# Attention stage of a macaron block: K features computed with tokens on the partitions, R in float16 parts

## The diff under test

Q and K leave PSUM as two float16 parts, scaled by 16 (64 x 1/4), in the space where the float32 copy lay. ScalarE writes the high part and the squares, both read from PSUM; VectorE writes the low part after them. R is scaled by 16 and split in two float16 parts once, before the stage. The product with R becomes three float16 products; the product of the squares stays float32, and its constant takes the scale of 1024, which the exponential divides out. For K, the token block is the stationary operand and R or the constant the moving one, so the result has tokens on the partitions: eight blocks of 128x128 with four products each. The exponential writes the K features straight to their buffer; the float32 buffer, the transposes and the copy are gone. ScalarE handles three of the four Q and K blocks before the high parts of the transposed output and the fourth behind them. TensorE's output products now wait for the Q features by a semaphore of their own.

```diff
         def in_arena(block, n):
             return arena[:, block * SEQ:(block + n) * SEQ].rearrange("p (k t) -> p k t", k=n)
 
-        qk = w_raw[:, :, :, :].rearrange("p w m d -> p (w m d)").rearrange("p (k t) -> p k t", k=2 * KD)
+        qk_hi, qk_lo = [v.rearrange("p (k t) -> p k t", k=2 * KD)
+                        for v in half_precision(w_raw[:, :, :, :].rearrange("p w m d -> p (w m d)"))]
         qk2 = in_arena(0, 2 * KD)
-        kf = in_arena(2 * KD, KD)
         o_tok = in_arena(3 * KD, KD).rearrange("p k t -> p (k t)")
 
 
...
             pool.tensor_copy(kv[:, :, P:P + NH],
                              same_head[:, :].rearrange("p (a h d) -> p a h d", a=1, d=HEAD_DIM)[:, :, :, 0]
                              .to_broadcast([P, KD, NH])).then_inc(s_const, 1)
-            pool.tensor_scalar(minus_half_head[:, :], same_head[:, :], -0.5, None, ALU.mult).then_inc(s_const, 1)
+            pool.tensor_scalar(minus_half_head[:, :], same_head[:, :], -0.5 * W_SCALE * R_SCALE, None, ALU.mult).then_inc(s_const, 1)
 
             def route_rstd(n, h, r):
                 at = route_mv(r)[:, :, 1:2]
...
             for i in range(4):
                 act.wait_ge(s_wT_pe, i + 1)
                 nc.scalar.activation(wT_hi[:, i, :, :].rearrange("p k d -> p (k d)"), ps[:, i, :], ACT.Copy,
-                                     scale=W_SCALE).then_inc(s_wT, 1)
+                                     scale=w_scale(i)).then_inc(s_wT, 1)
             act.wait_ge(s_wT_pe, 5)
             nc.scalar.mul(b1_cols[:, :], ps[:, 4, 0:E * FM], H_SCALE).then_inc(s_wT, 1)
             nc.scalar.mul(qk_bias[:, :], ps[:, 4, E * FM:E * FM + 2 * KD], QSCALE).then_inc(s_wT, 1)
+            nc.scalar.mul(qk_bias_up[:, :], ps[:, 4, E * FM:E * FM + 2 * KD], w_scale(0)).then_inc(s_wT, 1)
 
             def route_norm(n, h, r):
                 at = route_rows(r)
...
                     nc.scalar.activation(a_xn[:, j, :], x1[r % 2][:, j, :], ACT.Identity,
                                          scale=a_rs[:, j, 1:2], bias=a_rs[:, j, 0:1]).then_inc(s_axn, 1)
 
+            def heads_in(n, r, i):
+                c = QK_ORDER[i]
+                act.wait_ge(s_qkps, 2 * KD * n + i + 1)
+                if i == 0 and r >= 1:
+                    act.wait_ge(s_fps, 2 * KD * n)
+                nc.scalar.activation(qk_hi[:, c, :], ps[:, 4 + c, :], ACT.Identity,
+                                     bias=qk_bias_up[:, c:c + 1]).then_inc(s_qkhi, 1)
+                nc.scalar.activation(qk2[:, c, :], ps[:, 4 + c, :], ACT.Square, scale=1.0 / W_SCALE,
+                                     bias=qk_bias[:, c:c + 1]).then_inc(s_qk2, 1)
+
             def attend(n, h, r):
                 early, late, placed = r < NBAT, 1 <= r <= NBAT, r >= 2
                 if early:
...
                         nc.scalar.copy(a_xT_hi[:, k, :], ps[:, k, :]).then_inc(s_axhi, 1)
                 if placed:
                     route_exp(NBAT + n - 2, h, NBAT + r - 2)
+                if early:
+                    for i in range(3):
+                        heads_in(n, r, i)
                 if late:
                     act.wait_ge(s_otp, n)
                     if r >= 2:
...
                     for k in range(KD):
                         nc.scalar.copy(oT_hi[:, k, :], ps[:, k, :]).then_inc(s_ohi, 1)
                 if early:
-                    for i, c in enumerate(QK_ORDER):
-                        act.wait_ge(s_qk, 2 * KD * n + i + 1)
-                        if i == 0 and r >= 1:
-                            act.wait_ge(s_fps, 2 * KD * n)
-                        nc.scalar.activation(qk2[:, c, :], qk[:, c, :], ACT.Square).then_inc(s_qk2, 1)
+                    heads_in(n, r, 3)
                 if r < NBAT - 1:
                     norm(n + 1, h, r + 1)
                 if early:
...
                         act.wait_ge(s_fps, 2 * KD * n + c + 1)
                         if c == 0 and r >= 2:
                             act.wait_ge(s_ops, n - 1)
-                        nc.scalar.activation(qf[r % 2][:, c, :], ps[:, 4 + c, :], ACT.Exp).then_inc(s_f, 1)
+                        nc.scalar.activation(qf[r % 2][:, c, :], ps[:, 4 + c, :], ACT.Exp,
+                                             scale=1.0 / (W_SCALE * R_SCALE)).then_inc(s_f, 1)
                 if late:
                     route_norm(NBAT + n - 1, h, NBAT + r - 1)
                 if early:
-                    for c in range(KD):
-                        act.wait_ge(s_fps, 2 * KD * n + KD + c + 1)
-                        if c == 0 and r >= 1:
-                            act.wait_ge(s_ktps, n)
-                        nc.scalar.activation(kf[:, c, :], ps[:, 4 + KD + c, :], ACT.Exp).then_inc(s_f, 1)
+                    for i in range(2):
+                        act.wait_ge(s_fps, 2 * KD * n + KD + i + 1)
+                        if i == 0 and r >= 2:
+                            act.wait_ge(s_kvps, n - 1)
+                        nc.scalar.activation(kt[r % 2][:, 2 * i:2 * i + 2, :], tok_banks(6)[:, 2 * i:2 * i + 2, :],
+                                             ACT.Exp, scale=1.0 / (W_SCALE * R_SCALE)).then_inc(s_kt, 1)
                 if late:
                     route_evacuate(NBAT + n - 1, h, NBAT + r - 1)
-                if early:
-                    act.wait_ge(s_ktps, n + 1)
-                    if r >= 2:
-                        act.wait_ge(s_kvps, n - 1)
-                    nc.scalar.copy(kt[r % 2][:, :, :], tok_banks(6)).then_inc(s_kt, 1)
 
             norm(0, 0, 0)
             steps(act, 0, 3, NBAT - 1, NBAT + 2, attend)
...
                 if r == 0:
                     keep_warm(7, WARM_X1[1])
                 if late:
-                    pe.wait_ge(s_kt, b + 1)
+                    pe.wait_ge(s_kt, 2 * (b + 1))
                     pe.wait_ge(s_v, b + 1)
                     for m in range(KD):
                         mm = product(ps[:, 2, m * P:(m + 1) * P],
...
                     logits(NBAT + n - 2, h, NBAT + r - 2)
                 if late:
                     pe.wait_ge(s_kv, b + 1)
+                    pe.wait_ge(s_f, KD * (b + 1))
                     for bank, first, blocks in OUT_BANKS:
                         for g in range(first, first + blocks):
                             j, m = g // KD, g % KD
...
                 if early:
                     pe.wait_ge(s_axlo, KD * (n + 1))
                     if r >= 1:
-                        pe.wait_ge(s_kt, n)
+                        pe.wait_ge(s_kt, 2 * n)
                     for i, c in enumerate(QK_ORDER):
                         w, m = c // KD, c % KD
                         if c == 0 and late:
...
                         if j % 2 == 1:
                             mm.then_inc(s_yps, 1)
                 if early:
-                    for c in range(2 * KD):
+                    for c in range(KD):
                         if c == 0:
                             pe.wait_ge(s_qk, 2 * KD * (n + 1))
-                        nc.tensor.matmul(ps[:, 4 + c, :], r_heads[:, :], qk[:, c, :], start=True, stop=False)
-                        pe.wait_ge(s_qk2, 2 * KD * n + QK_ORDER.index(c) + 1)
-                        nc.tensor.matmul(ps[:, 4 + c, :], minus_half_head[:, :], qk2[:, c, :],
-                                         start=False, stop=True).then_inc(s_fps, 1)
+                            pe.wait_ge(s_qk2, 2 * KD * (n + 1))
+                        product(ps[:, 4 + c, :], [(r_hi[:, :], qk_hi[:, c, :]), (r_hi[:, :], qk_lo[:, c, :]),
+                                                  (r_lo[:, :], qk_hi[:, c, :]),
+                                                  (minus_half_head[:, :], qk2[:, c, :])]).then_inc(s_fps, 1)
+                    for j in range(NJ):
+                        for m in range(KD):
+                            c, at = KD + m, slice(j * P, (j + 1) * P)
+                            mm = product(tok_banks(6)[:, j, m * P:(m + 1) * P],
+                                         [(qk_hi[:, c, at], r_hi[:, :]), (qk_hi[:, c, at], r_lo[:, :]),
+                                          (qk_lo[:, c, at], r_hi[:, :]), (qk2[:, c, at], minus_half_head[:, :])])
+                        if j % 2 == 1:
+                            mm.then_inc(s_fps, 1)
                 if r == NBAT:
                     keep_warm(7, WARM_TAIL[2])
                 if late:
                     if early:
-                        pe.wait_ge(s_f, 2 * KD * n + KD)
+                        pe.wait_ge(s_f, KD * (n + 1))
                     rows_T(NBAT + b, h, NBAT + rb)
-                if early:
-                    pe.wait_ge(s_f, 2 * KD * (n + 1))
-                    for j in range(NJ):
-                        for m in range(KD):
-                            mm = nc.tensor.transpose(tok_banks(6)[:, j, m * P:(m + 1) * P],
-                                                     kf[:, m, j * P:(j + 1) * P], ident[:, :])
-                    mm.then_inc(s_ktps, 1)
 
             pe.wait_ge(s_const, N_CONST + 4)
```

(43 more changed lines are left out.)

## The program it belongs to

```python
# x: (8, 512, 256) float32; D = 256, 16 heads of 16
x = x + 0.5 * ffn(layernorm(x))     # top-1 routed, 8 experts, capacity 640
x = x + attention(layernorm(x))
x = x + 0.5 * ffn(layernorm(x))     # the same routed ffn again

def feature_map(x, R):              # R: (16, 16)
    x = x / sqrt(16)
    return exp(x @ R - 0.5 * sum(x * x, axis=-1, keepdims=True))

q, k, v = heads(x @ Wq.T + bq), heads(x @ Wk.T + bk), heads(x @ Wv.T + bv)
q_prime, k_prime = feature_map(q, R), feature_map(k, R)
kv = einsum('bhnd,bhne->bhde', k_prime, v)
z = 1.0 / (sum(q_prime, axis=-1) + 1e-08)
out = einsum('bhnd,bhde,bhn->bhne', q_prime, kv, z)
return merge(out) @ Wo.T + bo
```

## The kernel as it stood

| what | value |
|---|---|
| time, median of 3 runs | 817.54 us (816.84 to 819.61) |
| the profiled execution's own time | 819.71 us |
| its span | 818.0 us |
| busy, TensorE (PE) | 727.4 us (89%) |
| busy, VectorE (DVE) | 514.0 us (63%) |
| busy, ScalarE (ACT) | 368.7 us (45%) |
| busy, GpSimd (POOL) | 272.9 us (33%) |
| granted TensorE clock, mean | 0.954 of full speed |

### One profiled run, no edit

One profiled execution on the slowest core, in us unless ns is written; L12 is line 12 of the kernel. 1 busy time (PEld: TensorE's weight loads), 2 busy tenths in 40 slices (PEclk: granted clock), 3 DMA queues, 4 the chain that ended last, 5 costly groups with the idle time before them and its releaser, 6 DMA issues.

```text
span 818.0 us, 15457 instructions
## 1 busy us (share of the span) xinstructions
PE 727.4 (89%) x5695; PEld 544.5 (67%) x5695; DVE 514.0 (63%) x1174; ACT 368.7 (45%) x591; POOL 272.9 (33%) x245
## 2 busy tenths in 40 slices
PE   2457799999999999999999999987999999999993
PEld 2443588787777876466767676763687787777873
DVE  4890467767766763556668666743667767766751
ACT  3740446634743650433543354332545733744550
POOL 3377223451353343001232123224142352343232
PEclk9558799999999999999999999998999999999997
DMA  9972994342432003601220110101332331433000
GB/s 307 334 256 102 312 342 161 103 158 73 142 108 91 31 14 101 209 1 59 72 79 15 52 51 32 43 24 42 115 114 89 127 131 51 142 109 116 8 1 0
DMA packets 63657, 88.21 MB, mean 108 GB/s; under 512 B 5485, under 2 KB 56049, under 8 KB 63416
## 3 DMA queue, kind: packets, MB, share of 16 engines
q1 hardware_dynamic: 56696, 74.05, 27.6%
q0 software_dynamic: 6912, 13.51, 4.8%
HBM read 59.20 MB, written 38.04 MB: 119 GB/s over the span
## 4 chain that ended last, share of the span: by engine, by line
PE 57%; DVE 18%; issue 9%; POOL 7%; ACT 5%; DMA 3%; SPq 0%; POOLq 0%; DVEq 0%; ACTq 0%
PE ps L851 18%; PE ps L865 17%; PE ps L870 9%; PE ps L759 6%; POOL routed L526 4%; DVE w_lo L1164 3%; DVE xs L1149 2%; DVE r_st L1013 2%; DVE arena L1178 1%; PE ps L970 1%; PE ps L968 1%; ACT rows_first L731 1%; DVE arena L1276 1%; ACT r_xn_both L608 1%; ACT r_xn_both L664 1%
## 5 line engine op out<-in xcount | busy, mean ns | idle before, releaser
L664 ACT ACTIVATE arena<-ps,b_cols 128x640 f16<-128x640 f32 x128 | 101.8, 796 | 198.2 <-PE ps L851 114.9
L1178 DVE TENSOR_TENSOR arena<-r_xn_both,arena 128x640 f16<-128x640 f32 x128 | 123.4, 978 | 68.3 <-ACT r_xn_both L664 68.3
L851 PE MATMUL ps<-xT_hi,w_hi 128*128 128x320 f16 x512 | 111.3, 299 | 0.3 <-DVE xT_lo L1172 0.3
L851 PE MATMUL ps<-xT_hi,w_lo 128*128 128x320 f16 x512 | 111.3, 299 | 0.0
L851 PE MATMUL ps<-xT_lo,w_hi 128*128 128x320 f16 x512 | 111.3, 299 | 0.0
L664 ACT ACTIVATE r_xn_both<-ps,b_cols 128x640 f32<-128x640 f32 x128 | 101.2, 791 | 0.0
L865 PE MATMUL ps<-w_hi,arena 128*128 128x256 f16 x640 | 83.0, 273 | 15.6 <-DVE w_lo L1164 12.9
L551 POOL DMA_INDIRECT out_dram<-y_rows,y_idx x40 | 41.3, 1032 | 152.6 <-DVE y_rows L1193 129.5
L551 POOL DMA_INDIRECT x_rows<-y_rows,y_idx x40 | 41.1, 1028 | 153.1 <-DVE y_rows L1193 130.3
L541 POOL TENSOR_SCALAR w_hi<-w_sb 128x1024 f16<-128x1024 f32 x32 | 88.7, 2800 | 0.3
L1187 DVE SCALAR_TENSOR_TENSOR y_b<-ps,b_sb 128x256 f32<-128x256 f32 x80 | 33.9, 424 | 78.7 <-PE ps L870 78.7
(11 more groups left out here) (157 smaller groups left out, 1253.9 us busy)
## 6 DMA issues: line engine op xcount, KB each, us to landing
w_sb<-in_L_ffn_w_dram SPq DMA_DIRECT2D x32, 1024.0 KB, 6.1
routed<-filler SPq DMA_DIRECT2D x2, 5200.0 KB, 28.9
xe<-routed SPq DMA_DIRECT2D x14, 650.0 KB, 4.2
rows_first<-in_L_attn_x_dram SPq DMA_DIRECT2D x8, 512.0 KB, 8.0
out_dram<-rows SPq DMA_DIRECT2D x8, 512.0 KB, 3.1
x<-x_rows SPq DMA_DIRECT2D x7, 512.0 KB, 4.5
b_sb<-in_L_ffn_b_dram SPq DMA_DIRECT2D x1, 1024.0 KB, 14.1
xe<-routed SPq DMA_DIRECT2D x2, 390.0 KB, 3.6
```

What stands on the lines that cost most here:

```text
L664: nc.scalar.activation(dst.rearrange("p (a t) -> p a t", a=2), ps[:, b:b + 2, 0:HALF], ACT.Relu, scale=H_SCALE / W_SCALE, bias=b1_cols[:, ...
L851: mm = nc.tensor.matmul(ps[:, b + a, 0:HALF], w_part[:, k, m * P:(m + 1) * P], x_part[:, k, a * HALF:(a + 1) * HALF], start=(k == 0 and i ...
L1178: nc.vector.tensor_tensor(hT_lo[:, m, :], h_full[:, m % 2, :], hT_hi[:, m, :], ALU.subtract).then_inc(s_hlo, 1)
```

## Timing with the edit

Faster: a run takes 1.3% less time than it did.

The changed kernel took 807.61 us (median of 4 runs, 806.56 to 808.75); the kernel before took 818.12 us beside it (4 runs, 816.84 to 819.61). The ratio is 0.987, 95% interval 0.985 to 0.990, so about 10.5 us less.

The account below looks back on a forecast made before the run. The prediction took the path closing a batch, running through engines other than nearly always busy TensorE, as the bound. Gains of 4.2 us (six batches), 4 us (first two) and 1 us (last) made 9 us: 808.5 us, range 803 to 814.5.

Parts of the forecast that it names:

- The path, not TensorE's work: Attention stage, batch hand-over: the K features' transposes and copy go, 2.2 us, the larger part; TensorE's work shrinks only a little.
- What the path frees: Batch hand-over: of the 2.2 us of transposes and copy, about 1.6 us remain, as TensorE must still do other transposes.
- what VectorE takes back: KV product's mask: it follows the router's low parts and next statistics on VectorE, so kv waits about 1 us.
- The delay of the output rows: VectorE's low parts use its 1.29 us wait for GpSimd's scatters and rstd, pushing output rows 0.2 us at most.
- TensorE's own saving: Q and K feature products on TensorE: 6.9 us become 3.0 for Q and 3.4 for K, saving 0.5 us a batch.
- The first two batches: Attention stage, first two batches, which lack the GpSimd chain: 2 us gained in each, 4 us together.
- the rival: ScalarE's heads wait for the third projection; last low part delays V, norm shift, output rows 1 us+: about 822 us; slower 0.06.
- The last batches: Attention stage, later batches: 0.7 us for each of six under the GpSimd chain (4.2), and 1 us at the last.

## Review

### Why the prediction was right in direction and size, and where its terms were off

The change makes the K features directly with tokens on the partitions, so that the eight transposes and the copy behind them are gone; it also splits R, Q and K in float16 parts and moves a part of their work from VectorE to ScalarE. One event of each batch serves as a clock here: VectorE's mask of the KV product (K features times V), called the mask below, counted from the first batch to the eighth.

**The path, not TensorE's work, carries the gain: shown.** The prediction said that the transposes of the K features and the copy behind them (2.2 us a batch) were on the path that closes a batch, and that TensorE's shorter work was the small part. With the new layout alone, all products still float32, the kernel took 807.89 us, against 816.96 us before beside it and 807.61 us for the whole change. With the old layout and all the rest of the change it took 817.0 us, ratio 1.000. So the main cause of the 10.5 us is the layout: K features come out with tokens on the partitions, and eight transposes, a copy and two waits fall off the path. The float16 parts of R and ScalarE's part in Q and K bring nothing measurable: the kernel before took 818.12 us beside the whole change and 816.96 us beside the other runs, and by that much the 10.5 us and the 9.1 us of the layout alone differ.

The transposes are also work of TensorE, about 1.0 us a batch, so the gain could have been that work and not the path. Two runs speak against it. The kernel with the old layout spared TensorE 0.86 us a batch of products and gained nothing. The changed kernel, spared another 1.7 us a batch of products, stayed at 808.06 us, with 26.36 us from mask to mask in a steady batch where it had 26.35.

**What the path frees, and what VectorE takes back: shown, nearly as forecast.** The prediction had 1.6 us freed and about 1 us lost again, because the mask stands on VectorE behind the router's low parts and the next statistics. From VectorE's scaling of the router's rows to the KV product it took 458.22 - 452.73 = 5.49 us before and 449.30 - 445.45 = 3.85 us after, so 1.6 us were freed. These are the scalings in VectorE's timelines, before and after:

```profile
452.73 0.17 DVE L1036 SCALAR_TENSOR_TENSOR rows<-r_mv,rows 128x4 f32<-128x4 f32 x1 [1.41 <-POOL rows L510]
```

```profile
445.45 0.17 DVE L1054 SCALAR_TENSOR_TENSOR rows<-r_mv,rows 128x4 f32<-128x4 f32 x1 [1.40 <-POOL rows L519]
```

In the changed kernel the mask then starts 2.9 us after the product (449.30 to 452.24); before it was 433.05 - 430.95 = 2.1 us. So 0.8 us were lost. Where a steady batch was to gain 0.7 us, the masks show 0.96 to 0.99 us (27.34 to 26.35 us a batch). When the statistics ran in an earlier wait of VectorE, the time fell to 800.54 us, ratio 0.979 where the changed kernel has 0.987. So VectorE's stretch ahead of the mask held back the steady batches of the changed kernel, although TensorE's busy time in the stage, 196.84 of 205 us (333 to 538 us), looks like a bound. That the rest of the loop, through GpSimd and ScalarE, sets the remaining period is read from the chain of the trace; no run changed it.

**The delay of the output rows: nearly as forecast.** VectorE's low parts of Q and K were to fill its wait for GpSimd and to push the output rows by 0.2 us at most. In the changed kernel the rows start at 467.31 us, 0.43 us after GpSimd's last step ends (465.01 + 1.87); before it was 447.92, 0.33 us after 446.55 + 1.04. So it was 0.1 us. ScalarE got 13.9/8 = 1.7 us more a batch, where 1.3 us were forecast.

**TensorE's own saving: mis-sized.** The prediction took three small float16 products and one float32 square as 0.42 us a block of K, 3.4 us in all, and 0.5 us saved a batch. The timeline of the changed kernel has 0.445 us from block to block:

```profile
443.04 0.22 PE L775 MATMUL ps<-r_hi,w_raw 128*128 128x128 f16 x1
443.10 0.22 PE L775 MATMUL ps<-r_lo,w_raw 128*128 128x128 f16 x1
443.15 0.22 PE L775 MATMUL ps<-r_hi,w_raw 128*128 128x128 f16 x1
443.21 0.44 PE L775 MATMUL ps<-minus_half_head,arena 128*128 128x128 f32 x2
443.49 0.22 PE L775 MATMUL ps<-r_hi,w_raw 128*128 128x128 f16 x1
```

The float16 products start 0.055 us apart, as estimated by columns; the float32 one holds the engine for 0.28 us, where 0.26 us had been taken. In the kernel with the layout alone a block has two float32 products 0.22 us apart, 0.447 us (444.29 to 444.74). So splitting K in float16 parts saved nothing at 128 columns; all of the saving, 6.87 - 6.57 = 0.3 us a batch, lies in Q, where a block of 512 columns fell from 1.72 to 1.51 us. The Trainium skill, FP8 and Floating Point Precision, "TensorE Precision Notes", says that true float32 goes through the array in four passes. At 512 columns the rows agree (0.86 us against 0.22).

**The first two batches: 2 us each was forecast, 2.5 and 0.45 us came.** The first gained 2.5 us at equal clock, from the first Q/K product to the mask: 19.80 us before, 17.31 after. With the layout alone it was 349.12 - 331.34 = 17.78 us, with the old layout and the rest of the change 18.96: 2.0 us are the layout's, 0.8 us the shorter products', and both together give less than their sum.

For the second batch the prediction left two things out. It counted what VectorE takes back only in the later batches, but the same stretch stands here: the router's low parts begin at 370.56 us and the mask starts behind them and the statistics at 373.61, without a wait for TensorE. With the statistics moved into the earlier wait, the interval from the first to the second mask took 24.29 us instead of 25.36, so this cost 1.1 us. The other is the part of the change that it had priced as harmless: ScalarE takes the fourth block of Q and K behind the high parts of the output, VectorE's fourth low part follows it, and V and the output rows stand behind that. The chain of the changed kernel, start us, us, what:

```profile
357.43 0.59 ACT arena L725
358.02 0.59 ACT w_raw L702
358.61 0.59 ACT arena L704
...
359.95 0.95 DVE rows_first L1323
...
361.09 1.22 DVE rows_first L1328
...
362.38 1.20 DVE rows L1341 x2
```

This was the rival, the way in which the time could have ended on the other side. It is real in this batch: VectorE's scaling of the router's rows came 18.57 us after the first mask (348.25 to 366.82), and 17.88 us before the change and with the layout alone. But with the layout alone the second interval still was 25.49 us against 25.36, so this detour is not what keeps the gain small.

**The last batches gave more, and luck helped the sum.** The prediction had 0.7 us for each of the six later batches and 1 us at the last, 5.2 us together. The third to the eighth mask gained 7.5 us, the seventh 1.90 and the eighth 1.88 of them, and 0.39 us was lost again behind the eighth: 7.1 us. At the seventh and eighth mask there is no further batch whose statistics stand ahead on VectorE, so the freed path arrives whole (what gives 1.9 us and not 1.6 was not isolated). Moving the statistics supports this: it shortened the intervals up to the sixth mask by 5.4 us and left these two as they were (25.14 and 24.31 us against 25.11 and 24.30). So the step that failed in size is the same for the late and the second batch: where VectorE's stretch stands ahead of the mask, and where it does not. The terms for the first two batches came out 1.0 us too high and the others 1.9 us too low; that they partly cancel is luck. The terms add up to 9.2 us (9 us were stated), 10.0 us were in the traces at equal clock, and 10.5 us in the medians.

### What to carry to other kernels

When a result is transposed and copied only to feed the next product, see whether its own product can be made with the operands exchanged: here this was worth 9 us of 817 with all products still float32 (807.89 against 816.96 us), and cutting arithmetic on the busiest engine was worth nothing. When a path gets shorter, look at each engine's program order for what stands ahead of the step that the path now reaches: moving 1.9 us of statistics into an earlier wait gave 5.3 us more in the traces and 6 to 7 us in the medians. Splitting a float32 product in float16 parts saved TensorE 0.21 us at 512 columns and nothing at 128, where three parts and a float32 square cost as much as two float32 products.

### What the runs showed of the hardware that was not expected

A float32 product of 128 columns is dearer between float16 ones: 0.28 us behind float16 products, against 0.22 us in a row of float32 ones.

In the batches that were looked at, GpSimd lost 0.8 to 1.0 us where VectorE's addition of the output bias to x met it. In the changed kernel the power of the norm took 1.87 us, where it takes 1.04 us alone, while VectorE worked on that addition (GpSimd's and VectorE's timelines):

```profile
465.01 1.87 POOL L579 TENSOR_TENSOR a_rs<-a_mv,exponent 128x4 f32<-128x4 f32 x1 [0.16 <-POOL a_mv L575]
```

```profile
464.76 1.22 DVE L1323 TENSOR_TENSOR rows_first<-x,bo_sb 128x1024 f32<-128x1024 f32 x1
```

With the layout alone the addition ran at 464.49 us and met the fourth scatter, which took 1.98 us instead of 0.97. The Trainium skill, SBUF — State Buffer, "SBUF: two separate sides", says that GpSimd and VectorE share a port pair which one instruction holds whole, and that a VectorE instruction with two operands in SBUF holds it against a GpSimd instruction that reads SBUF. The traces agree: the power ended at 466.88 us, and the addition's end plus the power's own time is 465.98 + 1.04 = 467.02; for the scatter it is 466.55 against 465.71 + 0.97 = 466.68. No run here took the addition away.

ScalarE's instructions with a bias from SBUF took 0.69 us for 512 columns out of PSUM (the two passes over Q and K), its plain copies of the same size 0.58 to 0.60 us; what makes the difference was not tested.
